# Deformable convolution: the table of image corners written in whole 512-byte rows, and corner weights as hat functions

### What does this kernel compute?

```python
v = (x @ v_w + v_b).reshape(b_, h_, w_, G, C)                # G = 8, C = 32
deform = (x @ qd_w + qd_b).reshape(b_, h_, w_, G, K, 2)      # K = 9
scale = (x @ qs_w).reshape(b_, h_, w_, G, K, 1) + dscale
deform = (deform + prior) * jax.nn.sigmoid(scale) * MAX_SCALE
weights = (x @ qw_w + qw_b).reshape(b_, h_, w_, G, K)
px, py = ww + deform[..., 0], hh + deform[..., 1]
x0, y0 = jnp.floor(px), jnp.floor(py)
wx1, wy1 = px - x0, py - y0
wx0, wy0 = 1.0 - wx1, 1.0 - wy1
def gather(yi, xi):
    valid = ((yi >= 0) & (yi < h_) & (xi >= 0) & (xi < w_)).astype(v.dtype)
    yc = jnp.clip(yi, 0, h_ - 1).astype(jnp.int32)
    xc = jnp.clip(xi, 0, w_ - 1).astype(jnp.int32)
    return v[bidx, yc, xc, gidx] * valid[..., None]
samp = gather(y0, x0) * (wy0 * wx0)[..., None] + gather(y0, x0 + 1) * (wy0 * wx1)[..., None] \
     + gather(y0 + 1, x0) * (wy1 * wx0)[..., None] + gather(y0 + 1, x0 + 1) * (wy1 * wx1)[..., None]
out = jnp.einsum('bhwgkc,bhwgk->bhwgc', samp, weights).reshape(b_, h_, w_, G * C) @ out_w + out_b
```

### Which lines change?

`pixel_quads` replaces `pixel_pairs`. For each of the 128 tiles it makes four products from the resident transposed image (offset by 0 or 1 pixel, 0 or 1 row), adds the bias into a tile that holds whole 512-byte rows, and stores it with two transfers, one for each image row. All four images are done in one pass, unrolled. The border entries are gone: the corner is clamped into the image, and the weight of each corner is max(0, 1 - distance). Rounding down is done by adding and subtracting a large constant, and the window of the on-chip groups is found in floating point.

```diff
-    ROWS, COLS = H + 1, W + 1
-    quads = nc.dram_tensor("l3c_quads", (B * ROWS * SPARSE * COLS, 4 * CV), F32).ap()
-    entries = quads.rearrange("(b y g x) (d c) -> b y x d g c", b=B, y=ROWS, g=SPARSE, d=2)
+    quads = nc.dram_tensor("l3c_quads", (B * H * SPARSE * W, 4 * CV), F32).ap()
...
-                        for d, x in ((0, 0), (1, COLS - 1)):
-                            sp.dma_start(flat[:, :, x, d, :], zeros[0:parts, :].rearrange("p (n c) -> p n c", c=2 * CV)).then_inc(bordered, 16)
-                    sp.wait_ge(bordered, 32)
...
-        for half in range(B // 2):
-            pixel_pairs(nc, s, f"l3c{half}", v_w[:, DENSE * CV:V], v_b[:, DENSE * CV:V], entries, (half, half + B // 2), SPARSE, tokens if half == 0 else None)
+        pixel_quads(nc, s, "l3p", v_w[:, DENSE * CV:V], v_b[:, DENSE * CV:V], quads, SPARSE, tokens)
...
-                        c(v.tensor_copy(whole_id, place[:]), "whole_id")
-                        c(v.tensor_copy(whole, whole_id), "rounded")
-                        c(v.tensor_tensor(above, whole, place[:], ALU.is_gt), "above")
-                        c(v.tensor_tensor(whole, whole, above, ALU.subtract), "whole")
-                        at, corner_at = place[:, SETS:POINTS, :], whole[:, SETS:POINTS, :]
-                        c(v.tensor_tensor(share[:, k % 2, :, :, 1], at, corner_at, ALU.subtract), "far")
-                        c(v.tensor_scalar(share[:, k % 2, :, :, 0], share[:, k % 2, :, :, 1], -1.0, 1.0, ALU.mult, ALU.add), "near")
-                        for side, name in ((0, "near"), (1, "far")):
-                            c(v.tensor_scalar(inside, corner_at, 0.0 - side, float(W - 1 - side), ALU.max, ALU.min), f"{name}_at")
-                            c(v.tensor_tensor(inside, inside, corner_at, ALU.is_equal), f"{name}_in")
-                            c(v.tensor_tensor(share[:, k % 2, :, :, side], share[:, k % 2, :, :, side], inside, ALU.mult), f"{name}_kept")
-                        c(v.tensor_scalar(corner_at, corner_at, -1.0, float(W - 1), ALU.max, ALU.min), "in_image")
-                        c(v.scalar_tensor_tensor(entry, corner_at[:, :, 1], float(SPARSE * COLS), corner_at[:, :, 0], ALU.mult, ALU.add), "entry")
+                        at = place[:, SETS:POINTS, :]
+                        c(v.tensor_scalar(whole, at, -0.5, 0.0, ALU.add, ALU.max), "centred")
+                        c(v.tensor_scalar(whole, whole, float(W - 2), ROUND, ALU.min, ALU.add), "raised")
+                        c(v.tensor_scalar(whole, whole, -ROUND, None, ALU.add), "whole")
+                        c(v.tensor_tensor(share[:, k % 2, :, :, 0], at, whole, ALU.subtract), "near")
+                        c(v.tensor_scalar(share[:, k % 2, :, :, 1], share[:, k % 2, :, :, 0], -1.0, None, ALU.add), "far")
+                        shares = share[:, k % 2, :, :, :].rearrange("p n a d -> p (n a d)")
+                        c(v.scalar_tensor_tensor(shares, shares, -1.0, shares, ALU.mult, ALU.min), "away")
+                        c(v.tensor_scalar(shares, shares, 1.0, 0.0, ALU.add, ALU.max), "kept_near")
+                        c(v.scalar_tensor_tensor(entry, whole[:, :, 1], float(SPARSE * W), whole[:, :, 0], ALU.mult, ALU.add), "entry")
...
+def pixel_quads(nc, s, tag, v_w, v_b, quads, groups, tokens):
+    RING = 4
+    V = v_w.shape[1]
+    CV = V // groups
+    entries = quads.rearrange("(n r g x) c -> n r x g c", r=P // W, g=groups, x=W)
...
+            @block.scalar
+            def _(a):
+                for n in range(B):
+                    part = slice(n * IMAGE_TOKENS, (n + 1) * IMAGE_TOKENS)
+                    a.dma_start(tokens[:, part], s.xt[:, part]).then_inc(kept, 16)
+                a.wait_ge(kept, 16 * B)
...
+                for n in range(TILES):
+                    if n >= 2:
+                        p.wait_ge(summed, n - 1)
+                    for d in range(2):
+                        for y in range(2):
+                            first = P * n + W * y + d
+                            pixels = min(P, TOKENS - first)
+                            last = p.matmul(ps_v[n % 2][d][0:pixels, y * V:(y + 1) * V], s.xt[:, first:first + pixels], v_w, start=True, stop=True)
+                    last.then_inc(shown, 1)
...
+                for n in range(TILES):
+                    v.wait_ge(shown, n + 1)
+                    if n >= RING:
+                        v.wait_ge(stored[n % RING], 32 * (n // RING))
+                    for d in range(2):
+                        values = ps_v[n % 2][d][:, 0:2 * V].rearrange("p (y g c) -> p y g c", y=2, g=groups)
+                        last = v.tensor_tensor(corners[:, n % RING, :, d, :, :].rearrange("p g y c -> p y g c"), values, biases, ALU.add)
+                    last.then_inc(summed, 1)
...
+                for n in range(TILES):
+                    sp.wait_ge(summed, n + 1)
+                    for row in range(2):
+                        pixels = corners[row * W:(row + 1) * W, n % RING, :, :, :, :].rearrange("p g d y c -> p g (d y c)")
+                        sp.dma_start(entries[n, row], pixels).then_inc(stored[n % RING], 16)
```

More of the change, by code:

```diff
@@ L2570, in layer3 @@
     MAX_SCALE = 6.0
+    ROUND = 1.5 * 2.0 ** 23
     DENSE, SPARSE = WINDOW_GROUPS, GROUPS_V - WINDOW_GROUPS
@@ L2621, in layer3 @@
             lower = mt.sbuf("l3c_lower", [P, 1])
-            zeros = mt.sbuf("l3c_zeros", [P, 2 * 20 * CV])
-            zeroed, bordered = mt.sem("l3c_zeroed"), mt.sem("l3c_bordered")
             with nc.Block() as block:
@@ L2629, in _ @@
                     q.iota(entry_id[:].rearrange("p (g k) -> p g k", g=SPARSE),
-                           [[COLS, SPARSE], [0, K]], base=SPARSE * COLS + 1, channel_multiplier=0).then_inc(ids_set, 1)
+                           [[W, SPARSE], [0, K]], base=0, channel_multiplier=0).then_inc(ids_set, 1)
                     q.iota(reach_id[:], [[1, REACH]], base=0, channel_multiplier=0).then_inc(ids_set, 1)
@@ L2636, in _ @@
                     c = Chain(v, step)
-                    v.memset(zeros[:], 0.0).then_inc(zeroed, 1)
                     v.wait_ge(ids_set, 5)
@@ L2648, in _ @@
                     for b in range(B):
-                        c(v.tensor_scalar(first_entry[:, b, :], entry_id[:], float(b * ROWS * SPARSE * COLS), None, ALU.add))
+                        c(v.tensor_scalar(first_entry[:, b, :], entry_id[:], float(b * H * SPARSE * W), None, ALU.add))
                     by_point = offset_b[:].rearrange("p (g k) a -> p g k a", g=GROUPS_V)
@@ L2675, in layer3 @@
             place = ms.sbuf("l3c_place", [P, POINTS, 2])
[L2676 to L2679, removed]
+            whole = moe.cut(P, 2 * FAR).rearrange("p (n a) -> p n a", a=2)
             weight = moe.cut(P, POINTS)
@@ L2689, in layer3 @@
             total, base = (moe.cut(P, SETS) for n in range(2))
-            window_id = moe.cut(P, SETS).bitcast(I32)
+            window = moe.cut(P, SETS)
             along_x = moe.cut(P, SETS)
@@ L2709, in layer3 @@
                             for n in ([f"spread{m + 1}"] if m + 1 < TRIPLES else []) + [f"set{3 * m + i}" for i in range(3)]])
[L2710 to L2713, removed]
+            find = Steps(ms.sem("l3c_find"), ["scales", "offset", "scaled", "place", "clipped", "centred", "raised", "whole", "near",
+                                              "far", "away", "kept_near", "entry", "entry_at", "weight", "weighted",
+                                              "held", "beyond", "beyond_abs", "kept", "both", "total", "window_x", "window_up", "window", "base", "along_y",
                                               "along_x", "apart", "apart_abs", "hat", "cross"])
@@ L2887, in windows @@
                         c(v.tensor_tensor(total, total, weight[:, 0:SETS], ALU.mult), "total")
-                        c(v.tensor_scalar(window_id, whole[:, 0:SETS, 0], 0.0, float(W - 1), ALU.max, ALU.min), "window_x")
-                        c(v.tensor_scalar(window_id, window_id, WINDOW.bit_length() - 1, None, ALU.arith_shift_right), "window_id")
-                        c(v.tensor_scalar(base, window_id, float(H), -float(WINDOWS * H // 2), ALU.mult, ALU.add), "base")
+                        c(v.tensor_scalar(window, held[:, :, 0], 1.0 / WINDOW, -0.5, ALU.mult, ALU.add), "window_x")
+                        c(v.tensor_scalar(window, window, 0.0, ROUND, ALU.max, ALU.add), "window_up")
+                        c(v.tensor_scalar(window, window, -ROUND, None, ALU.add), "window")
+                        c(v.tensor_scalar(base, window, float(H), -float(WINDOWS * H // 2), ALU.mult, ALU.add), "base")
                         pe_sets.need(v, f"spread{TRIPLES - 1}", n - 2)
                         c(v.tensor_tensor(along_y[:, k % 2, :], base, held[:, :, 1], ALU.add), "along_y")
-                        c(v.scalar_tensor_tensor(along_x, window_id, -float(WINDOW), held[:, :, 0], ALU.mult, ALU.add), "along_x")
```

(43 more changed lines are left out.)

### What did one profiled run look like?

The page is one execution under the profiler, slowest core; times in us unless marked ns, Lnnn a source line. Parts: engine busy times, 40 slices in busy tenths (PEclk is TensorE's granted clock), DMA queues, the critical chain, the costliest instruction groups (busy, mean ns, idle before and its releaser), DMA issues. The chain is left out here.

```text
span 20073.9 us, 247210 instructions
## 1 busy us (share of the span) xinstructions
PE 13963.3 (70%) x66798; PEld 10581.1 (53%) x66799; DVE 10977.9 (55%) x24610; ACT 5484.1 (27%) x9357; POOL 9412.7 (47%) x9924
## 2 busy tenths in 40 slices
PE   0183284236588788888595578888888888888887
PEld 0182132122355588888463366666666666666665
DVE  9922233532777533333213467676767766667675
ACT  0010121223232211111122233333334333433332
POOL 0000403121100177777200477777777777777775
PEclk9555597558799655555695688888888888888887
DMA  0051011111000111111003422222222222222222
GB/s 25 17 67 46 31 50 50 27 46 52 16 12 11 16 8 8 8 8 8 5 0 71 82 54 54 54 54 54 54 54 54 54 54 54 54 54 54 54 54 55
DMA packets 974513, 795.44 MB, mean 40 GB/s; under 512 B 554271, under 2 KB 839247, under 8 KB 972365
## 3 DMA queue, kind: packets, MB, share of 16 engines
q0 software_dynamic: 315936, 525.94, 11.4%
q1 hardware_dynamic: 657390, 253.25, 6.0%
q10 hardware_dynamic: 576, 8.39, 0.1%
HBM read 619.52 MB, written 167.86 MB: 39 GB/s over the span
## 5 line engine op out<-in xcount | busy, mean ns | idle before, releaser
L2829 POOL DMA_INDIRECT l3c_taps<-l3c_quads,l3c_entry_at x6912 | 6548.8, 947 | 2122.5 <-issue 2062.8
L2796 PE MATMUL l3c_ps_set<-l3c_table,x_turned 128*128 (+1 forms) x18432 | 5216.1, 445 | 1022.8 <-DVE x_turned L2922 994.2
L2796 PEld LDWEIGHTS l3c_ps_set<-l3c_table,x_turned 128*128 128x128 f32 x18432 | 3812.1, 211 | 2212.5 <-DVE x_turned L2922 846.7
L2301 POOL DMA_INDIRECT l2m_taken<-l2f_table,l2m_source x2192 | 2073.6, 946 | 708.1 <-issue 703.8
L2747 ACT ACTIVATE x_turned<-l3c_ps_wide,l3c_slab_row 128x384 f32<-128x384 f32 x3072 | 1532.0, 582 | 2766.6 <-PE l3c_ps_wide L2781 2756.7
L2934 DVE TENSOR_TENSOR l3c_taps<-l3c_taps,l3c_ps_corner 128x1152 f32<-128x1152 f32 x768 | 1037.1, 1350 | 1793.7 <-DMA l3c_taps<-l3c_quads,l3c_entry_at 1793.3
L2936 DVE TENSOR_REDUCE x_turned<-l3c_taps 128x32 f32<-128x1152 f32 x768 | 1637.4, 2132 | 26.4
L2781 PE MATMUL l3c_ps_wide<-ident,x_turned 128*128 128x128 f32 x4608 | 765.1, 309 | 567.9 <-ACT x_turned L2747 557.3
L2750 ACT ACTIVATE x_turned<-x_turned 128x1536 f32<-128x1536 f32 x768 | 1140.0, 1484 | 24.3
L2922 DVE TENSOR_TENSOR x_turned<-l3c_ps_set,x_turned 128x288 f32<-128x288 f32 x2304 | 931.3, 451 | 379.5 <-PE l3c_ps_set L2796 326.4
L2781 PEld LDWEIGHTS l3c_ps_wide<-ident,x_turned 128*128 128x128 f32 x4608 | 686.4, 214 | 752.7 <-ACT x_turned L2747 581.8
(11 more groups left out here) (647 smaller groups left out, 19553.2 us busy)
## 6 DMA issues: line engine op xcount, KB each, us to landing
l3c_taps<-l3c_quads,l3c_entry_at POOLq DMA_INDIRECT x6912, 2.5
l3c_quads<-l3c_two_rows SPq DMA_DIRECT2D x520, 96.0 KB, 2.4
l2m_taken<-l2f_table,l2m_source POOLq DMA_INDIRECT x2192, 2.6
s_mix<-in_L_conv_weights SPq DMA_DIRECT2D x64, 512.0 KB, 10.1
l_slots<-l0z_empty SPq DMA_DIRECT2D x1, 18432.0 KB, 66.5
l0e_row<-l_slots SPq DMA_DIRECT2D x72, 256.0 KB, 2.8
l_results<-l0e_result SPq DMA_DIRECT2D x72, 256.0 KB, 2.4
l_slots<-l1z_empty SPq DMA_DIRECT2D x1, 10240.0 KB, 37.6
```

The source lines that it names most:

```text
L2301: q.indirect_dma_start(taken[:, k, j, :], None, table, bass.IndirectOffsetOnAxis(ap=source[:, k, j:j + 1], axis=0)).then_inc(gathered[k], 16)
L2796: last = p.matmul(ps_set[i][:, 0:WIDE], hats[:, m % 2, j, i * P:(i + 1) * P], values, start=(j == 0), stop=(j == SLABS - 1))
L2829: q.indirect_dma_start(taps[:, g, j - g * K, :], None, quads, bass.IndirectOffsetOnAxis(ap=entry_at[:, k, j:j + 1], axis=0)).then_inc(fetc ...
```

### What were the times without the change?

| What | Value |
|---|---|
| Span of the trace | 20073.9 us |
| Busy: PE, DVE, ACT, GpSimd | 13963.3, 10977.9, 5484.1, 9412.7 us |
| The table-writing stage (both passes of `pixel_pairs`) | 10803 to 11259 us |
| 17 issues of stores by SyncE, back to back, at 11100.20 us | 14.16 us |
| First and last gather of the sampling loop | 11276.5 and 19931.8 us |
| DMA, first 30 us of the table-writing stage (with the copy of the tokens, 8.39 MB) | 312 GB/s, engines 85% busy |
| DMA queue q1 between 3000 and 3400 us (loads and stores of another layer, 497 bytes a packet on average) | 28512 packets, 14.16 MB, 12.5% of 16 engines |

### What was predicted before the run?

GpSimd's gathers were taken to bound the sampling loop, which gains nothing, and SyncE's issue the table-writing stage, which falls from 453 to about 230 us: 20047 - 223 - 5 = 19820 us, range 19780 to 19935.

### Did it help?

Run time went down by 1.1%.

The kernel with the change takes 19825.82 us (median of 4 runs, 19822.71 to 19848.97) against 20049.65 us before: ratio 0.9889, 95% interval 0.9871 to 0.9906, 223.8 us or 1.1% less; the slowest run after is faster than the fastest before (20046.53 us). The prediction was 19820 us.

| Stretch, us | Before | After | Difference |
|---|---|---|---|
| start of the trace to the first row numbers that GpSimd writes for layer 3 | 10640.8 | 10635.8 | -5.0 |
| from there to the table-writing stage (border stores gone) | 162.4 | 158.9 | -3.4 |
| table-writing stage | 456.0 | 237.5 | -218.5 |
| its end to the first gather | 17.4 | 15.0 | -2.4 |
| first gather to last gather | 8655.3 | 8655.9 | +0.6 |

The account below looks back on a forecast made before the run.

Parts of the forecast that it names:

- border stores and the first tile's chain: Outside the table-writing stage: the first tile's chain and the border stores were to give some 5 us.
- What paces the stage before: Table-writing stage before: SyncE's issue of 520 stores, 0.86 us each, sets the pace; DMA engines 67% busy.
- What paces it after: Table-writing stage after: the pace passes from SyncE's issue to DMA, 200 us, and TensorE, 191 us; stage about 230 us.
- 256 x 0.603 = 154 us for SyncE: Table-writing stage after: SyncE issues 256 stores at 0.603 us each, 154 us in all.
- 28 ns a piece, from another layer: Table-writing stage, DMA: 98304 pieces of 512 bytes at the table's earlier stretch's 28 ns, over 16 engines 172 us.
- the copy of the tokens: Table-writing stage, DMA: copying 8.39 MB at 312 GB/s takes 27 us, making 200 us with the pieces.
- fill and mutual waits: Table-writing stage after: with these added to the overlapping engine times, the stage takes about 230 us instead of 453.
- 191 us were forecast for its 1024 passes: Table-writing stage, TensorE: 512 products of two passes take 191 us, or 340 us at the stage's clock of 0.50.
- a clock that rises: Table-writing stage, TensorE: closely following products raise the clock as in the loop; at the low clock throughout, near 19930 us.
- At most 184 us: Table-writing stage, VectorE: 256 adds, one of half the width below 0.36 us, so at most 184 us.
- The loop: Sampling loop: GpSimd's gathers bound it, the dropped vector operations end nothing there, so it gains nothing.
- The way to the other side that was named: Sampling loop: new vector mix slows GpSimd's issue 3%, 260 us over 6912 gathers, kernel 20080 us; slower 0.04.

### Why was the prediction right in its time, and where a step was off?

The time was forecast as 19820 us and came out at 19825.82.

*Where the gain lies.* The prediction put nearly all of it into the stage that writes the table, 223 us out of 453 (a slip: the bounds that it gives for the stage make 456), and 5 us into border stores and the first tile's chain. The traces show 218.5 of 456.0 us, and 3.4 + 2.4 us; another 5.0 us lie ahead of the code that changed, where the traces of the changed kernel and its variants differ by up to 6.6 us among themselves. **The main cause is the number of stores: 520 of 384 pieces of 256 bytes became 256 of 384 pieces of 512 bytes, in a stage that SyncE's one queue paces, at 0.85 us a store before and 0.84 after.** With 256-byte pieces put back and all else as changed, the stage took 374.6 us instead of 237.5, and the kernel 19970.84 instead of 19825.82 us. So the larger pieces give 137.1 of the 218.5 us. The other 81.4 us, by subtraction, came with the unrolled single pass: with the 256-byte pieces put back SyncE needs 0.69 us a store (13 in 8.97 us), where before it needed 0.85 (235 stores between 11050 and 11250 us) with register work between issues of 0.603 us. That difference times 520 stores is some 80 us; it and the second pass's start were not tried apart.

*What paces the stage before.* It said: SyncE's issue, since the DMA engines were 67% busy. Right: between 11050 and 11250 us SyncE waited for nothing, all its time went into issues and register work, and with constant addresses the same 256-byte stores, still issued one behind the other, gained 0.15 us each.

*What paces it after.* Here a step failed. The prediction took 256 x 0.603 = 154 us for SyncE and let the pace pass to the DMA engines and TensorE, at about 200 us. Measured, an issue took 0.800 us in the median and the next one began 0.04 us later: 256 stores at 0.84 us are 215 us, and the one queue stayed the pace. The issue was the term that was mis-sized, 0.603 us taken over from pieces of half the size. The pieces explain most of its new size: the queue's packets took 0.894 x 150 x 16 / 71422 = 30.0 ns in the mean, and a store's 384 pieces and 16 packets of 4 bytes, spread evenly over 16 engines, are 25 x 30.0 ns = 0.75 us of the 0.84 (an estimate). That is more than the 0.576 us that the same issue took when a second queue carried half of the stores. What fills the other 0.09 us, in which an engine idles though stores are ready, is not shown. For 256 bytes the same sum is 25 x 22.4 ns = 0.56 us, less than SyncE's 0.63 to 0.69, and there the issue paces. The queue of the changed kernel, 10840 to 10990 us:

```profile
q1 hardware_dynamic: 71422, 35.11, 89.4%
```

The forecast of 28 ns a piece, from another layer, was thus close (30.0), but its sum of 172 us, 200 with the copy of the tokens, treated the engines as the limit, and the stage ran at 128 x 1.68 = 215 us plus some 22 us at the start. With the stores spread over two queues the period went from 1.68 to 1.44 us a tile, the traffic from 235 to 275 GB/s and the kernel to 19803.36 us; with the same bytes in pieces of 3072 bytes it went to 1.41 us and 19797.69 us. So neither the engines nor the bytes were at their end. (These runs and those of the changed kernel are of two series; in the later one the kernel before was 5.6 us slower, so the gains are a little larger than the times show.) The Trainium skill, page "DMA: Bandwidth & Descriptors", section "Issuing engines are not separate DMA queues", says that starting transfers on several engines saves only the sequencer's time, usually small beside the transfer itself. Here that saving was 28.5 us of a stage of 237.5, and the traffic rose with it, so the measurement decides.

That the time came out all the same was in part luck: the stores took 215 us where 172 were forecast, the start some 22 where the copy was put at 27, and the 30 us allowed for fill and mutual waits made up for the difference.

*TensorE.* 191 us were forecast for its 1024 passes at the loop's clock, and a clock that rises since the products follow each other. They took 199.7 us busy. In the stage's steady stretch the granted clock was 1.00, the level of 2.4 GHz, where the stage before had 0.50, 1.2 GHz. The forecast's 187 ns a pass at 0.89 would be 166 ns at 1.00; a pass took 138.17 / 717 = 193 ns there, and 173 and 170 ns (145.00 / 838 and 144.52 / 852) with two queues and with 3072-byte pieces, where TensorE was hardly ever idle. So the scaling by columns held where TensorE set the pace, and the sum came near 199.7 us because the higher clock and the longer passes nearly cancelled. How the clock follows the work is seen at the start, where the first stores queue beside the copy of the tokens (windows after, same columns):

```profile
10800.00:10805.00 5.00, 5.00 (x31) 4.80 (x31) 3.06 (x6) 0.00 (x0) 0.00 (x0) 0.98 1.01 416
10805.00:10810.00 5.00, 0.59 (x4) 0.29 (x2) 0.00 (x0) 0.00 (x0) 0.00 (x0) 1.00 1.03 407
10810.00:10815.00 5.00, 0.00 (x0) 0.00 (x0) 0.00 (x0) 0.00 (x0) 0.00 (x0) 0.54 1.02 407
10815.00:10820.00 5.00, 0.00 (x0) 0.00 (x0) 0.78 (x2) 0.00 (x0) 0.00 (x0) 0.50 0.95 275
10820.00:10825.00 5.00, 4.71 (x17) 4.71 (x18) 2.28 (x5) 0.00 (x0) 0.00 (x0) 0.59 0.94 238
10825.00:10830.00 5.00, 5.00 (x32) 4.76 (x31) 4.03 (x8) 0.00 (x0) 0.00 (x0) 1.00 0.93 232
```

Busy, it stands near 1.00; TensorE idles until the first stores land, and the clock falls to 0.50; it works again between 10820 and 10825 us, still at 0.59, and has 1.00 in the row after that.

*VectorE.* At most 184 us were forecast, 130.7 were used. It waited 89.7 us for stores to land and so passed the queue's pace on to TensorE, but set none itself.

*The loop.* The prediction gave it nothing, since the gathers' issue bounds it: 8655.3 us before, 8655.9 after. With vector work put back, 322 us of it in the loop where the change had dropped 181 (VectorE busy between first and last gather: 6017.4 us before, 5836.6 after, 6158.2 in this run), the loop took 8659.3 us and the kernel 19860.23 us; on the path it would have made the loop longer by most of the 322 us. The reason holds; the size is not exactly zero, since the three runs that differ from the changed kernel only in how the table is stored had loops of 8637.5 to 8641.6 us (in their traces and in this one the gathers of an unchanged layer took 943 to 944 ns, against 946 in the traces of before and after). Hat functions in place of inside tests are thus worth little here. Whether the 181 us that were dropped gave a few us of the 224 stays open: the trace of before and the trace of after show no difference in the loop. The way to the other side that was named, gathers slowed by the new mix of vector operations, did not come: 947 ns a gather before, 948 after.

### What carries over to other kernels?

When stores follow each other without a gap on one queue, count them, and count their pieces: here a store cost at least the larger of what its issuing engine needs and what its pieces take in that queue (0.69 against 0.56 us with 256-byte pieces, 0.576 against 0.75 with 512, where it cost 0.84), and going from 256- to 512-byte pieces halved the count at nearly the same price a store. An issue that grew longer with the pieces (0.632 to 0.800 us) and shrank again when a second queue took half of the stores (0.576 us) was held up by its queue; then fewer, longer pieces or a second queue paid, until TensorE paced, at 1.4 us a tile. Vector work off the path that a gather queue sets is worth little: 322 us more of it cost the kernel about 29 us (34.4 by the medians, less the 5.6 between the two series), and 181 us less showed nothing in the loop. A row of a profile that joins many issues says nothing of the gaps between them: with two queues, 7 issues of 0.576 us stood in one row of 9.47 us.

### What was not expected of the hardware?

- One queue of 512-byte pieces stood at 89% of the engines' time and 235 GB/s, while two queues with the same stores reached 275 GB/s at a summed share of 1.04, at 30 ns a packet in both.
- By bytes over the engines' time (21.26, 35.11 and 41.71 MB in 0.807, 0.894 and 0.877 of 150 us on 16 engines), stores in pieces of 256, 512 and 3072 bytes moved 11.0, 16.4 and 19.8 bytes a ns and engine. One piece took 23.0, 30.9 and 152.8 ns in the mean; each store also sent 16 packets of 4 bytes, of 9 ns each, which pull the mean packet of the queue below that. The Trainium skill, page "DMA: Bandwidth & Descriptors", section "Specifications", gives 512 bytes as the least transfer for line rate; these rows agree that 256 bytes is the worse size, and show 512 still below what 3072 reaches.
- Register work for a store's address cost SyncE about 0.15 us a store (0.85 against 0.69 us), over a sixth of its time in the stage before.
- Vector work beside the gathers is not quite free for GpSimd: with 322 us of it added, 6912 gathers took 6554.0 us instead of the 6532.4 us in the kernel with two queues. The cause was not looked for.
